# Later layers of a fused transformer stack: another order of the pipeline stages on TensorE, ScalarE and VectorE

**Trace summary.** One profiled execution on the slowest core, in us unless ns is written; L12 is line 12 of the kernel. 1 busy time (PEld: TensorE's weight loads), 2 busy tenths in 40 slices (PEclk: granted clock), 3 DMA queues, 4 the chain that ended last, 5 costly groups with the idle time before them and its releaser, 6 DMA issues. The chain is left out here.

```text
span 3210.7 us, 48004 instructions
## 1 busy us (share of the span) xinstructions
PE 2925.7 (91%) x18048; PEld 1172.8 (37%) x18048; DVE 1481.2 (46%) x3536; ACT 2332.2 (73%) x2586; POOL 214.9 (7%) x193
## 2 busy tenths in 40 slices
PE   1998998999999999999999999489999999999986
PEld 0221221222222222222222222266666666666654
DVE  6221220322441333232421311668888888866574
ACT  2999999999999999999999999223343334333332
POOL 0000000000000000000000000111111111111110
PEclk9999999999999999999999999699999999999998
DMA  3411111311211221111210110221122111111010
GB/s 115 141 41 36 59 39 36 101 37 35 89 37 35 83 68 42 57 42 43 69 55 28 45 42 21 81 66 53 53 78 66 59 59 59 46 56 50 26 47 21
DMA packets 125601, 177.69 MB, mean 55 GB/s; under 512 B 42248, under 2 KB 100616, under 8 KB 125128
## 3 DMA queue, kind: packets, MB, share of 16 engines
q1 hardware_dynamic: 122392, 172.53, 16.7%
q10 hardware_dynamic: 2992, 2.23, 0.2%
HBM read 107.62 MB, written 67.11 MB: 54 GB/s over the span
## 5 line engine op out<-in xcount | busy, mean ns | idle before, releaser
L717 ACT ACTIVATE probs<-ps 128x1024 f32<-128x1024 f32 x2048 | 1894.4, 1173 | 87.0 <-PE ps L456 83.6
L585 PE MATMUL ps<-probs,vals 128*32 128x512 f32 x8192 | 1094.2, 607 | 0.0
L456 PE MATMUL ps<-qT,kT 64*128 64x512 f16 x4096 | 730.3, 387 | 109.8 <-DMA kT<-split_dram 28.1
L456 PEld LDWEIGHTS ps<-qT,kT 64*128 64x128 f16 x4096 | 173.5, 93 | 1152.0 <-ACT probs L717 1025.3
L872 DVE COPY sums<-ps 128x512 f32<-128x512 f32 x64 | 44.3, 692 | 502.3 <-PE ps L585 502.3
L585 PEld LDWEIGHTS ps<-probs,vals 128*32 128x32 f32 x8192 | 162.0, 108 | 294.2 <-issue 232.8
L1310 PE MATMUL layers_ps<-yT,weight_mem 128*128 128x512 f32 x512 | 227.6, 595 | 11.2 <-ACT hT L1551 10.0
L1316 PE MATMUL layers_ps<-weight_mem,hT 128*128 128x256 f32 x1024 | 231.5, 380 | 0.0
L1578 ACT ACTIVATE gate<-layers_ps 128x512 f32<-128x512 f32 x96 | 57.3, 597 | 224.9 <-PE layers_ps L1464 224.8
L1316 PEld LDWEIGHTS layers_ps<-weight_mem,hT 128*128 128x128 f32 x1024 | 193.0, 190 | 29.8
L1464 PE MATMUL layers_ps<-n4T,weight_mem 128*128 128x512 f16 x768 | 176.7, 384 | 7.3 <-DVE n4T L1801 7.3
(11 more groups left out here) (224 smaller groups left out, 2607.6 us busy)
## 6 DMA issues: line engine op xcount, KB each, us to landing
split_dram<-parts SPq DMA_DIRECT2D x28, 768.0 KB, 3.7
qT<-split_dram SPq DMA_DIRECT2D x126, 128.0 KB
kT<-split_dram SPq DMA_DIRECT2D x126, 128.0 KB
heads_dram<-result SPq DMA_DIRECT2D x64, 128.0 KB, 7.4
q_in<-q_dram SPq DMA_DIRECT2D x16, 512.0 KB, 3.3
n_in<-n_dram SPq DMA_DIRECT2D x16, 512.0 KB, 3.4
x_in<-x_dram SPq DMA_DIRECT2D x16, 512.0 KB, 5.2
out_dram<-y_out SPq DMA_DIRECT2D x16, 512.0 KB, 4.3
```

Of the source, the lines that this page charges most:

```text
L456: last = nc.tensor.matmul(SCORES[slot][:, n * BANK:(n + 1) * BANK], kT[buf][rows, j * P:(j + 1) * P], qT[buf][rows, q0:q0 + BANK], start=T ...
L585: mm = nc.tensor.matmul(ACC[32 * c:32 * c + 32, :], vals[buf][:, j, :], probs[:, j % PROBS, c * BANK:(c + 1) * BANK], start=(j == 0), stop ...
L717: nc.scalar.activation(probs[:, j % PROBS, half * T // 2:(half + 1) * T // 2], SCORES[slot_of(at)], ACT.Exp, scale=OPERAND_SCALE ** -2).th ...
```

**Starting point.**

| | before |
|---|---|
| time, median of 3 runs | 3211.97 us (3211.22 to 3213.11) |
| span of the profiled execution | 3210.7 us |
| TensorE busy | 2925.7 us (91%) |
| VectorE busy | 1481.2 us (46%) |
| ScalarE busy | 2332.2 us (73%) |
| later layers, 2230 to 3211: TensorE, VectorE, ScalarE busy | 911.0, 755.5, 355.9 us of 981.0 |

**Reference program.**

```python
def reference(x, ...):
    x = x + _layernorm(_L0_attn_ref(_layernorm(x), rotation, entangle))   # softmax attention, 16 heads of 16
    x = x + _layernorm(_L0_ffn_ref(_layernorm(x), W_r, W_k, W_v, mu_r, mu_k))  # mixes each token with the one before
    x = x + _layernorm(_L1_attn_ref(_layernorm(x), wq, wk, wv, w1, b1, w2, b2, g1, be1, g2, be2))
    x = x + _layernorm(_L1_ffn_ref(_layernorm(x), w_gate, w_up, w_down))  # integer weights, SiLU gate
    return x

# _L0_ffn_ref:  sigmoid(xr @ W_r.T) * (relu(xk @ W_k.T)**2 @ W_v.T)
# _L1_attn_ref: linear attention, then a feed-forward with GELU
Q, K = elu(q) + 1, elu(k) + 1
KV  = einsum('nshd,nshv->nhdv', K, v)                 # a sum over all tokens of a sequence
out = einsum('nlhd,nhdv,nlh->nlhv', Q, KV, 1 / (Q . sum(K) + eps))
h = gelu(layernorm(x + out) @ w1.T + b1);  y = x + out + h @ w2.T + b2
# _L1_ffn_ref:  (silu(x @ wg.T) * (x @ wu.T)) @ wd.T
```

**Patch.** Only the order of the stages in three of the four lists changes; every stage, its instructions, its waits and the memory stay the same.

```diff
 PE_ORDER = {
     "fill": "mix uT k mix_r q mix_k val v kv".split(),
-    "all": "fc0 mix fc1 uT mix_k mix_r nT val up0 up1 proj0 up2 up3 proj1 msg proj2 up4 up5 proj3 v k down0 yT down1 down2 q kv down3".split(),
-    "thin": "msg mix uT q v mix_k mix_r val k kv yT".split(),
-    "drain": "fc0 fc1 nT proj0 up0 up1 proj1 up2 up3 proj2 msg proj3 up4 up5 down0 yT down1 down2 down3".split()}
+    "all": "fc0 mix fc1 uT mix_k mix_r nT val up0 up1 proj0 up2 up3 proj1 msg proj2 up4 up5 proj3 k v yT down0 down1 q down2 down3 kv".split(),
+    "thin": "msg mix uT v q mix_k mix_r val yT k kv".split(),
+    "drain": "fc0 fc1 nT proj0 up0 up1 proj1 up2 up3 proj2 msg proj3 up4 up5 down0 down1 down2 yT down3".split()}
 ACT_ORDER = {
     "fill": "mix uT k mix_r mix_k q v keep_x1".split(),
-    "all": "fc0 mix fc1 uT mix_k mix_r nT keep up0 up1 high0 high1 up2 up3 high2 high3 up4 up5 high4 high5 v k yT q keep_x1".split(),
-    "thin": "mix uT v mix_k mix_r q k keep_x1 yT".split(),
-    "drain": "fc0 fc1 keep nT up0 up1 high0 high1 up2 up3 high2 high3 up4 up5 high4 high5 yT".split()}
+    "all": "fc0 mix fc1 mix_k uT nT mix_r up0 up1 high0 up2 high1 up3 high2 up4 keep high3 up5 high4 high5 v yT k keep_x1 q".split(),
+    "thin": "mix uT q v mix_k mix_r k yT keep_x1".split(),
+    "drain": "fc0 fc1 nT up0 high0 up1 up2 high1 high2 up3 keep high3 up4 up5 high4 high5 yT".split()}
 DVE_ORDER = {
     "fill": "mix k_low in0 k_feat q_low in1 q_feat f in2 x2 kv n2 u".split(),
-    "all": "ffn x4 b2 mix out n4 in0 n4_low f up0 up1 low0 low1 x2 up2 up3 low2 low3 msg n2 up4 up5 low4 low5 u y k_low o k_feat in1 q_low in2 q_feat kv diag".split(),
-    "thin": "msg mix y in0 q_low in1 f q_feat x2 k_low n2 k_feat in2 u kv diag".split(),
-    "drain": "x4 b2 ffn n4 out n4_low up0 up1 low0 low1 up2 up3 low2 low3 msg up4 up5 low4 low5 y o diag".split()}
+    "all": "ffn x4 mix out in0 n4 n4_low b2 f up0 low0 up1 x2 low1 up2 up3 low2 msg up4 low3 n2 up5 low4 low5 y k_low in1 k_feat o q_low u kv diag in2 q_feat".split(),
+    "thin": "msg mix in0 q_low in1 y q_feat f in2 k_low k_feat x2 kv diag n2 u".split(),
+    "drain": "x4 b2 ffn n4 out n4_low up0 low0 up1 up2 low1 low2 up3 low3 msg up4 up5 low4 low5 y o diag".split()}
 SP_ORDER = dict.fromkeys(PE_ORDER, "load_in load_msg load_x2 x2 n2 q_feat out".split())
```

**Estimate beforehand.** TensorE is nearly always busy in a full iteration, but the loop closes over VectorE, as `mix_k` waits for `mix`. Start -12.5, iteration 3 -2, drain -6.5, full iterations +9: -12 us, 3200 us, range 3187 to 3212 us.

**Effect.** The kernel now needs 0.69% less time.

| | before | after |
|---|---|---|
| time, median of 4 runs | 3212.03 us (3211.22 to 3213.11) | 3190.67 us (3189.27 to 3190.98) |
| ratio to before | 1 | 0.9931, 95% interval 0.9918 to 0.9945 |
| span of the profiled execution | 3210.7 us | 3189.2 us |
| TensorE, VectorE, ScalarE busy | 2925.7, 1481.2, 2332.2 us | 2931.9, 1461.8, 2329.2 us |

The kernel is 21.4 us faster; 12 us were forecast. VectorE is busy 19.4 us less, although it executes exactly the same instructions. That is the first thing to explain: an order does not by itself shorten an instruction.

The account below looks back on a forecast made before the run.

Parts of the forecast that it names:

- The start: Start of the pipeline, where TensorE waits for `diag` and `k_feat`: about 12.5 us less up to `mix_k` of iteration 3.
- Iteration 3: Iteration 3 of the pipeline: 2 us less, because `y` no longer waits behind `u`.
- The full iterations: Seven full iterations: `mix` comes some 1.2 us later in each, +9 us together.
- The new order leaves the same VectorE work between `low5` and `mix`, so what counts is its pauses: Full iteration on VectorE: work unchanged, 0.83 us pause before `k_low` gone, a new pause before `k_feat`.
- The cost of the order itself: Full iteration: VectorE's new pause before `k_feat`, behind ScalarE's copies, table load and exponential, puts `mix` some 1.2 us later.
- The strongest way to the other side: Late `low5` and the pause before `k_feat` add up: 3 to 4 us per full and nearly full iteration, near 3220 us.
- The drain: Drain: `yT` moves behind `down2`, which hides the 1.64 us wait for `y`; four iterations, -6.5 us.

**Why the prediction was right within its range and wrong in one of its terms.**

The kernel was forecast to fall from 3212 to 3200 us, within 3187 to 3212, and fell to 3190.7, 21.4 us less. Two causes carry that. The front of the pipeline (iterations 0 to 2) takes 12.8 us less, as forecast. And in the full iterations, whose period runs from one start of `mix_k` on TensorE to the next, one word of the change decided: the place of `b2`, GpSimd's addition of a bias row. Moved, it no longer runs beside VectorE's stage `mix`, for which `mix_k` waits, and `mix` is 2.0 us shorter in each of the iterations 5 to 11. That more than pays for what the new order of the other stages costs there. That the time lies in the range says nothing for this last part: the forecast had it with the wrong sign.

- **The start: right.** The forecast was 12.5 us less up to iteration 3, because VectorE's stages `diag`, `k_low` and `k_feat`, for which TensorE waits, now come ahead of longer ones that it does not wait for at once. The two traces show 12.8 us, and with the old lists of iterations 0 to 2 put back the changed kernel took 3202.4 instead of 3190.7 us. Iteration 3 was forecast 2 us shorter and is 3.5 us shorter (59.1 instead of 62.7 us); with `b2` put back it took 61.1, so the order of the other stages gave 1.6 of that and the place of `b2` 2.0.
- **The full iterations: wrong in sign, +9 us forecast, -5.3 us measured.** The step that failed is "The new order leaves the same VectorE work between `low5` and `mix`, so what counts is its pauses". The instructions are the same, their lengths are not. While GpSimd's addition of `b2` ran, the first operation of `mix` that writes `xk` took 2.72 us instead of 0.74. The 26.5 us that the forecast counted from `k_feat` to `mix` carried this length over into an order in which the two no longer meet: they measured 24.5. The forecast passed over `b2` because VectorE has no stage of that name. With `b2` alone put back, the 26.5 us were there, and the changed kernel took 3219.1 us, 28 us more and more than the kernel before (ratio 1.0017); with `b2` alone moved, the kernel before took 3201.2 us. This shows the cause from both sides. In iteration 12 the two still meet in the changed kernel, and there nothing is won: the period that ends there is 1.4 us longer than before.
- **The cost of the order itself: right in size, the part of the pause not shown.** A period 1.2 us longer was forecast, from the pause that VectorE makes before `k_feat` until ScalarE has copied, loaded a table and done an exponential. With `b2` moved in both, the old order has a period of 72.4 us and the new one 73.5; with `b2` in its old place in both, the periods are 74.4 and 78.5, of which 3.0 are the clock (below): 1.1 us both times. And `k_feat` starts when it was forecast to, 49.0 us after `mix_k` (48.9). But with the exponential put ahead of the copy of `yT` the pause fell from 1.42 to 0.47 us and the period stayed 73.5: two other waits took its place. So the order costs 1.1 us, but this pause is not its only cause.
- **What was missing beside it: TensorE's clock.** The strongest way to the other side was given as 3 to 4 us in each full iteration, ending near 3220 us. With `b2` put back it was 4.1 us a period against the kernel before (78.5 against 74.4) and 3219.1 us, but 3.0 of the 4.1 come from a term that the forecast did not have: TensorE waited 3.55 us before `mix_k`, its granted clock went to half, and `mix_k` took 6.71 instead of 3.69 us.
- **The drain: -6.5 us forecast, -1.8 us between the two traces, -1.8 to -11.8 us over all traces; the clock was left out.** The drain is iterations 14 to 20, in which no new chunk enters. The four waits of 1.6 to 1.8 us that TensorE's transpose `yT` had for `y` are gone, as forecast. At full clock an iteration is then 2.0 us shorter: from `down0` to the next `fc0` the fourth took 6.1 us instead of 8.1. But behind the wait of 2.4 us for `low5`, the VectorE stage ahead of `down0`, the granted clock fell to half in the other three, `down0` to `down2` took 5.7 us instead of 4.1, and the stretch took 7.7 to 7.9 us, hardly less than the 7.9 to 8.0 before. The new order is not needed for such falls: with `b2` alone moved and the old drain lists, the clock fell in three of the four iterations too, and there the wait for `y`, 0.39 instead of 1.64 us, absorbed it. Why it fell nowhere there in the kernel before stays open. From iteration 14 to the end the three runs with the old drain lists took 284.6 to 289.9 us and the four with the new ones 278.1 to 282.8, so the forecast size is within what they show; with the old lists put back the kernel took 3193.8 us, about 3 us more, with intervals that overlap.

What blocks `xk`: both of its tensor inputs, `n1T` and `xk`, lie in SBUF, and GpSimd's addition reads SBUF too. `xk` began 0.39 us after the addition and ended 0.55 us after it, so it did its 0.74 us of work about when the addition was done. `n4_low`, which takes one input from PSUM, began in the middle of the same addition when `b2` alone was moved, and took its usual 1.23 us. The Trainium skill, "SBUF — State Buffer", section "Who interferes with whom", says that a VectorE instruction with two SBUF inputs contends with a GpSimd instruction that reads SBUF, and that contention for the port pair that the two share is an exclusive lock. These rows agree: 2.72 us against 0.74 with two inputs from SBUF, 1.23 us unchanged with one. But two inputs are not needed for it: in the kernel before, two operations of the kind TENSOR_SCALAR, whose one tensor input lies in SBUF, met the addition too and took 2.58 us instead of 0.48 (line 1670, iteration 4) and 2.51 instead of 0.41 (line 1638, iteration 2). Why these were held up the runs do not show.

**What to carry to other kernels.**

When a change reorders stages, go through every engine that reads the lists, also the one off the critical path, and ask for each pair that will now overlap, or no longer overlap, whether one holds the other up; the length of an instruction in a row is its length beside its neighbours of that time. A wait of TensorE that is taken away is worth its length only while the clock holds: look at the granted clock behind the next wait, in more than one trace. And put the parts of a reordering on the chip one by one: here the change without one of its words was slower than the kernel before.

**What the runs showed of the hardware that was not expected.**

- A VectorE operation of 0.74 us took 2.72 us beside one GpSimd addition of 2.56 us, which itself took 2.35 us in the iterations of the changed kernel in which it did not meet this operation. The profile shows this as a longer instruction and not as a wait.
- TensorE's granted clock fell from 2.4 to 1.2 GHz behind each of the six waits of 3.2 to 3.6 us before `mix_k` in the run with `b2` put back. Behind waits of 2.4 us it fell in some iterations and not in others, also with the same list and the same wait: with the old drain lists, in none of the first four drain iterations of the kernel before and in three of them with `b2` alone moved. A fall made the matmuls behind it 1.3 to 3.0 us longer (2.72 instead of 1.47 us, 5.7 instead of 4.1, 6.71 instead of 3.69).
